# Attention with an adjacency bias: half of the keys' scores made with the keys on the partitions

## What was changed

A step (a "slot") is now one head of one tile of 128 queries for the row part, and there are 16 slots in a phase (a group of four heads by half of the queries), 8 phases in a batch, 1024 slots in all.

- Row part, per slot: the scores of all 1024 keys are still made (for the maximum), now on 96 partitions (three stacked parts in place of four) into one single-buffered PSUM tile. VectorE's instruction writes the 1024 results into a ring of SBUF rows (the upper 512 are overwritten later); ScalarE takes the exponent of the lower 512 keys alone; four blocks are transposed, and ScalarE brings them.
- Column part, per slot, 20 slots later: scores of 128 upper keys by 512 queries, one matmul on 98 partitions (`col_scores`). Two of the 98 rows bring in the row's maximum, which was transposed, stored to HBM and loaded into `q_st`. VectorE adds the transposed adjacency (`add_bias`), ScalarE takes the exponent of two slots in one instruction, and four 512-wide products per four slots need no transposes.
- The sums of the column half: GpSimd adds the 128x2048 tiles (`gather`), a matmul with ones sums over the partitions (unit `sum`), four transposes bring that to the queries (`sT`), VectorE inverts, and four more transposes (`rB`) bring the reciprocal back.
- v is made directly as keys by channels (24 matmuls of 256 columns for two tiles), without the transposes back. The normalisation moves from VectorE to GpSimd, except in the first batch. Adjacency is loaded in pieces, by rows and by columns.

```diff
-T_LAG = 10
-PV_LAG = 12
+PH = 2 * G
+SL = 16
+RT = 4
+CT = T - RT
+COL_AT = SL + LAG
+ROW_PV_AT = 9
+COL_PV_AT = COL_AT + 5
+STACK = 96
+DEPTH = STACK + 2
+PLACES = ((2, 2, 3, 3), (4, 4, 6, 6), (7, 7, 8, 8), (11, 11, 12, 12), (14, 14, 15, 15))
+UNITS_OF = (
+    ((("q", 1), 0), (("v", 0, 2), 0), (("q", 2), 0), (("v", 0, 3), 0), (("o", 0), -1)),
...
+    ((("k", 3, 0), 0), None, (("k", 3, 1), 0), None, None),
+    ((("q", 7), 0), None, (("q", 0), 1), None, None),
+    ((("k", 0, 0), 1), None, (("k", 0, 1), 1), (("v", 0, 0), 1), None),
+)
...
+        put((s,), ("m", (ph - 1) % PH), -1 if ph == 0 else 0)
+        put((s + 9,), ("sum", (ph - 2) % PH), -1 if ph < 2 else 0)
+        put((s + 10,), ("sT", (ph - 2) % PH), -1 if ph < 2 else 0)
+        put((s + 13,), ("rB", (ph - 2) % PH), -1 if ph < 2 else 0)
...
-        scores = psum("scores", [P, 2, N])
+        s1 = psum("s1", [P, 2, HN])
+        s2 = psum("s2", [P, 2, HN])
...
+                elif kind == "sum":
+                    wait(pe, acc_done, bb * TILES + (unit[1] + 1) * CT)
+                    for j in range(J):
+                        last = nc.tensor.matmul(side[j * HD:(j + 1) * HD, :], ones[:, :], acc[:, j, :], start=True,
+                                                stop=True, tile_position=(0, j * HD))
...
+            def row_scores(b, s):
...
+                wait(pe, max_done, b * SLOTS + s)
+                for c in range(2):
+                    mm = nc.tensor.matmul(s1[:, c, :], q_st[0:STACK, h % 4, j, tl * P:(tl + 1) * P],
+                                          k_st[0:STACK, g % 2, j, c * HN:(c + 1) * HN], start=True, stop=True)
+                mm.then_inc(s1_done, 1)
+            def col_scores(b, h, u):
...
+                wait(pe, biased, b * COLS + h * UN + u - 1)
+                nc.tensor.matmul(s2[:, u % 2, :], k_st[0:DEPTH, h // 2 % 2, j, mi * P:(mi + 1) * P],
+                                 q_st[0:DEPTH, h % 4, j, :], start=True, stop=True).then_inc(s2_done, 1)
+            def transposes(b, s):
+                wait(pe, row_exp, b * SLOTS + s + 1)
+                wait(pe, t_brought, b * SLOTS + s)
+                for mi in range(RT):
+                    mm = nc.tensor.transpose(blockT[:, mi * P:(mi + 1) * P], srow[:, s % 4, mi * P:(mi + 1) * P],
+                                             ident[:, :])
+                mm.then_inc(t_done, 1)
...
+            def col_products(b, first, last, h, i):
...
+                for j in range(J):
+                    mm = nc.tensor.matmul(o_acc[j * HD:(j + 1) * HD, h % 2, :], v(j), probs[:, i % 2, j, :],
+                                          start=False, stop=i == CT - 1, tile_position=(0, j * HD))
+                mm.then_inc(col_pv, 1)
...
+                    if s < SLOTS:
+                        row_scores(b, s)
+                    unit = col_unit(b, first, s, COL_AT)
+                    if unit:
+                        col_scores(*unit)
+                    place = in_pass(b, first, s - 2)
+                    if place:
+                        transposes(*place)
+                    tile = row_tile(b, first, s, COL_PV_AT)
+                    if tile:
+                        col_products(tile[0], first, last, *tile[1:])
+                    tile = row_tile(b, first, s, ROW_PV_AT)
+                    if tile:
+                        row_products(tile[0], first, last, *tile[1:])
+                    for _, u, off, p, e in here(s, first, last):
+                        side_part(b + off, u, p, e, index(b, first, last, u, off))
...
+            def row_step(b, s):
...
+                nc.vector.tensor_tensor_reduce(out=both, in0=s1[:, :, :], in1=adj_row[:, n % 2], scale=-2.0, scalar=BIG,
+                                               op0=ALU.add, op1=ALU.min, accum_out=row_max[:, h % 4, at:at + 1]
+                                               ).then_inc(max_done, 1)
+            def add_bias(b, h, u):
...
+                    wait(dve, acc_done, b * TILES + n - 1)
+                nc.vector.tensor_tensor(probs[:, u // J % 2, u % J, :], s2[:, u % 2, :], adj_col[:, n % 2, :], ALU.add
+                                        ).then_inc(biased, 1)
...
+            def gather(b, h, i, summed):
+                if i == 0:
...
+                    nc.gpsimd.tensor_copy(acc[:, :, :], probs[:, 0]).then_inc(acc_done, 1)
+                else:
...
+                    nc.gpsimd.tensor_tensor(acc[:, :, :], acc[:, :, :], probs[:, i % 2], ALU.add).then_inc(acc_done, 1)
```

More of the change, by code:

```diff
@@ L18 @@
 KC = D // P
[L19 to L21 removed]
+HN = N // 2
 EPS = 1e-5
@@ L24 @@
 BIG = 3.0e38
-T_LAG = 10
-PV_LAG = 12
[L29 to L32, removed]
-def plan():
[L36 to L63, removed]
@@ L66 @@
-PLAN = plan()
[L69 to L94, removed]
+PH = 2 * G
+SL = 16
+SLOTS = PH * SL
+RT = 4
+CT = T - RT
+UN = J * CT
+COLS = PH * UN
+TILES = PH * CT
+LAG = 4
+COL_AT = SL + LAG
+ROW_PV_AT = 9
@@ new lines, with put @@
+COL_PV_AT = COL_AT + 5
+STACK = 96
+DEPTH = STACK + 2
+TAIL = 38
+O_LOAD = (8, 10, 12, 20, 27, 33, 36, 42)
+O_END = (143, 145, 147, 149, 158, 159, 160, 163)
+O_END_LOAD = (138, 139, 140, 147, 149, 151, 153, 162)
+HT_AT = (84, 86, 91, 94, 100, 102, 108, 111)
+XN_LOAD = (72, 74, 76, 86, 88, 93, 96, 102)
+STATS_AT = (77, 79, 82, 89, 92, 96, 99, 105)
+PLACES = ((2, 2, 3, 3), (4, 4, 6, 6), (7, 7, 8, 8), (11, 11, 12, 12), (14, 14, 15, 15))
+UNITS_OF = (
[8 rows of a table added]
+)
+def plan():
+    rows = []
+    def put(slots, unit, off):
+        for p, s in enumerate(slots):
+            rows.append((s, unit, off, p, p == len(slots) - 1))
+    for ph in range(PH):
+        s = ph * SL
+        put((s,), ("m", (ph - 1) % PH), -1 if ph == 0 else 0)
+        put((s + 9,), ("sum", (ph - 2) % PH), -1 if ph < 2 else 0)
+        put((s + 10,), ("sT", (ph - 2) % PH), -1 if ph < 2 else 0)
+        put((s + 13,), ("rB", (ph - 2) % PH), -1 if ph < 2 else 0)
+        for place, item in zip(PLACES, UNITS_OF[ph]):
+            if item:
+                put([s + k for k in place], *item)
+    put((SLOTS - 2,) * 4, ("v", 0, 1), 1)
+    for t in range(T):
+        put((HT_AT[t],), ("hT", t), 1)
+    return sorted(rows, key=lambda r: r[0])
@@ new lines, in tail_plan, with units @@
+def tail_plan():
+    rows = [(128, ("m", PH - 1), 0, 0, True), (137, ("sum", PH - 2), 0, 0, True), (138, ("sT", PH - 2), 0, 0, True),
+            (141, ("rB", PH - 2), 0, 0, True), (153, ("sum", PH - 1), 0, 0, True), (154, ("sT", PH - 1), 0, 0, True),
+            (157, ("rB", PH - 1), 0, 0, True)]
+    for t in range(T):
+        for p in range(4):
+            rows.append((O_END[t], ("o", t), 0, p, p == 3))
+    return sorted(rows, key=lambda r: r[0])
+PLAN = plan()
+END = tail_plan()
+def units(first, last):
+    rows = [r for r in PLAN if not (first and r[2] < 0) and not (last and r[2] > 0)]
+    return rows + END if last else rows
@@ new lines @@
+UNITS = {(f, la): units(f, la) for f in (False, True) for la in (False, True)}
+RANK = {v: {(u, off): n for n, (u, off) in enumerate((u, off) for _, u, off, p, _ in rows if p == 0)}
+        for v, rows in UNITS.items()}
+SPLIT = ("hT", "k", "q", "m")
+SPLIT_RANK = {v: {x: n for n, x in enumerate(x for x in r if x[0][0] in SPLIT)} for v, r in RANK.items()}
+MID = (False, False)
+FIRST = (True, False)
+LAST = (False, True)
+HEAD = ([("hT", t) for t in range(4)] + [("k", 0, 0)] + [("hT", t) for t in range(4, T)]
+        + [("k", 0, 1), ("q", 0), ("v", 0, 0), ("v", 0, 1)])
@@ L180, in adj_gnn @@
         const_loaded = sem("const_loaded")
+        half_set = sem("half_set")
+        ones_set = sem("ones_set")
+        shift_set = sem("shift_set")
+        xh_loaded = [sem(f"xh_loaded{t}") for t in range(T)]
         w_arrived = {n: sem(f"w{n}_arrived") for n in "qkv"}
@@ L285, in bodies, with row_tile, col_unit @@
+        def row_tile(b, first, s, behind):
+            place = in_pass(b, first, s - behind)
+            if place and place[1] % 4 == 0:
+                return place[0], place[1] // SL, place[1] % SL // 4
+            return None
+        def col_unit(b, first, s, behind):
+            place = in_pass(b, first, s - behind)
+            return (place[0], place[1] // SL, place[1] % SL) if place else None
+        def bodies(eng, body):
             body(0, True, False)
@@ L288, in bodies, with here, ending, to_retire @@
             body(B - 1, False, True)
-            tail()
-        def units_ending(tick, first, last):
-            return [(g, u) for s, g, u, _, end in PLAN if s == tick and end and exists(g, u, first, last)]
+        def here(slot, first, last):
+            return [r for r in UNITS[first, last] if r[0] == slot]
+        def ending(slot, first, last):
+            return [(u, off) for _, u, off, _, e in here(slot, first, last) if e]
+        def to_retire(slot, first, last, shift):
+            return [x for x in ending(slot - 1, first, last) if (x[0][0] == "m") == shift]
@@ new lines, in slots_of, with room_count, head_bank, stack_before @@
```

(227 more changed lines are left out.)

921 lines of the change are left out of this document (396 added, 525 removed), and 4 rows, old and new, of the table UNITS_OF.

## What the kernel has to compute

```
h = relu(layernorm(x))                      # x: 8 x 1024 x 512, f32
q, k, v = h @ Wq.T, h @ Wk.T, h @ Wv.T      # 16 heads of 32
a = einsum('bhnd,bhmd->bhnm', q, k) * 512 ** -0.5 + (adj + adj)[:, None]
a = where(any(a != 0, axis=-1, keepdims=True), a, -inf)
p = softmax(a, axis=-1)                     # NaN becomes 0
out = x + (einsum('bhnm,bhmd->bhnd', p, v) as 8 x 1024 x 512) @ Wo.T
```

## The kernel as it stood

| | before |
|---|---|
| time, median of 2 runs | 3058.03 us (3056.96 to 3059.1) |
| profiled execution: its time; its span | 3053.76 us; 3051.9 us |
| TensorE matmul (PE) busy | 2887.2 us, 95% |
| TensorE weight load (PEld) busy | 2272.9 us, 74% |
| VectorE (DVE) busy | 2072.9 us, 68% |
| ScalarE (ACT) busy | 2085.9 us, 68% |
| GpSimd (POOL) busy | 51.5 us, 2% |
| chain that ended last | PE 81%, issue 8%, ACT 5%, DVE 4% |

### One profiled run, no edit

How to read it: one execution, slowest core, us unless ns; L and a number is a source line. 1 busy time by engine, 2 the same in 40 slices (tenths; PEclk the granted TensorE clock), 3 DMA queues, 4 the chain that set the end, 5 groups by cost and what they waited for, 6 DMA issues and landing times.

```text
span 3051.9 us, 83148 instructions
## 1 busy us (share of the span) xinstructions
PE 2887.2 (95%) x30272; PEld 2272.9 (74%) x30272; DVE 2072.9 (68%) x3781; ACT 2085.9 (68%) x3716; POOL 51.5 (2%) x132
## 2 busy tenths in 40 slices
PE   6999999999999999999899998999989999999998
PEld 4777777777677776777777777777776777777775
DVE  5667766777567775677756777567775677756774
ACT  4677756777567774777747776577765777657774
POOL 0000000000000000000000000000000000000000
PEclk8999999999999999999999999999999999999999
DMA  7333333224322243223432234322343233432221
GB/s 243 116 80 77 113 115 86 75 71 123 106 81 72 74 134 93 82 67 78 139 88 81 67 88 126 95 74 70 92 119 98 71 77 91 128 89 70 67 54 43
DMA packets 235489, 283.29 MB, mean 93 GB/s; under 512 B 38544, under 2 KB 133904, under 8 KB 234288
## 3 DMA queue, kind: packets, MB, share of 16 engines
q1 hardware_dynamic: 235056, 277.63, 32.6%
HBM read 120.19 MB, written 23.07 MB: 47 GB/s over the span
## 4 chain that ended last, share of the span: by engine, by line
PE 81%; issue 8%; ACT 5%; DVE 4%; SPq 1%; DMA 1%; ACTq 0%; DVEq 0%; POOL 0%; POOLq 0%
PE blockT L494 23%; PE side L464 17%; PE o_acc L504 16%; PE scores L529 15%; PE side L480 7%; ACT probs L650 3%; DVE probsT L819 2%; PE side L475 1%; PE scores L480 1%; ACT probsT L619 1%; SPq L331 1%; DVE hT_lo L706 1%; ACT part_hi L597 1%; ACT hT_hi L575 1%; ACT part_hi L608 0%
## 5 line engine op out<-in xcount | busy, mean ns | idle before, releaser
L810 DVE CUSTOM_DVE_ANT_0 scores<-scores,adj_sb 128x1024 f32<-128x1024 f32 x1024 | 1257.7, 1228 | 671.6 <-PE scores L529 666.4
L650 ACT ACTIVATE probs<-scores,neg_max 128x1024 f32<-128x1024 f32 x1024 | 1145.6, 1119 | 194.4 <-DVE neg_max L810 151.7
L494 PE MATMUL blockT<-ident,probs 128*128 128x128 f32 x8192 | 1177.7, 275 | 52.3 <-DVE probsT L819 47.5
L494 PEld LDWEIGHTS blockT<-ident,probs 128*128 128x128 f32 x8192 | 967.9, 141 | 319.2 <-DVE probsT L819 78.6
L619 ACT ACTIVATE probsT<-blockT 128x512 f32<-128x512 f32 x1280 | 757.3, 600 | 611.7 <-PE blockT L494 587.2
L529 PE MATMUL scores<-k_stack,q_stack 128*128 128x512 f32 x2048 | 736.6, 441 | 61.1 <-issue 26.8
L464 PE MATMUL side<-hT_hi,w_part 128*128 128x512 f32 x1488 | 622.9, 432 | 3.4 <-DMA w_part<-wv_split 3.4
L819 DVE COPY probsT<-blockT 128x512 f32<-128x512 f32 x768 | 525.8, 685 | 107.8 <-PE blockT L494 99.0
L504 PE MATMUL o_acc<-probsT,v_sb 128*32 128x128 f32 x16384 | 500.3, 274 | 0.0
L504 PEld LDWEIGHTS o_acc<-probsT,v_sb 128*32 128x32 f32 x16384 | 431.6, 110 | 62.3 <-issue 60.3
L529 PEld LDWEIGHTS scores<-k_stack,q_stack 128*128 128x128 f32 x2048 | 330.4, 190 | 197.7 <-issue 97.6
(11 more groups left out here) (62 smaller groups left out, 838.2 us busy)
## 6 DMA issues: line engine op xcount, KB each, us to landing
xbuf<-in_x SPq DMA_DIRECT2D x128, 256.0 KB, 3.2
adj_sb<-in_adj SPq DMA_DIRECT2D x64, 512.0 KB, 4.2
k_stack<-part_hi SPq DMA_DIRECT2D x504, 64.0 KB, 2.0
k_stack<-part_lo SPq DMA_DIRECT2D x504, 64.0 KB, 2.0
q_stack<-part_hi SPq DMA_DIRECT2D x504, 64.0 KB, 2.0
q_stack<-part_lo SPq DMA_DIRECT2D x504, 64.0 KB, 2.0
out<-xbuf SPq DMA_DIRECT2D x64, 256.0 KB, 2.1
w_part<-wk_split SPq DMA_DIRECT2D x31, 512.0 KB, 4.4
```

The lines of the kernel that those rows point to most:

```text
L494: last = nc.tensor.transpose(blockT[:, mi % 2, j * P:(j + 1) * P], probs[:, t % 2, j, mi * P:(mi + 1) * P], ident[:, :])
L650: nc.scalar.activation(probs[:, t % 2, j, :], scores[:, s % 2, :], ACT.Exp, bias=neg_max[:, g % 2, t * J + j:t * J + j + 1], scale=-1.0, a ...
L810: nc.vector.tensor_tensor_reduce(out=scores[:, s % 2, :], in0=scores[:, s % 2, :], in1=adj_sb[:, t, :], scale=-2.0, scalar=BIG, op0=ALU.ad ...
```

## Forecast, written ahead of the run

TensorE was taken to bound the kernel, busy for 95% of the span. Its sum falls by about 110 us to some 2945 us; a net 35 us of waiting added gives 2980 us, range 2860 to 3140 us.

## Timing with the edit

New time over old: 1.1209, so slower.

| | before | after |
|---|---|---|
| time, median of 2 runs | 3058.03 us | 3427.76 us (3425.3 to 3430.22) |
| ratio, 95% interval | | 1.1209 (1.1161 to 1.1257), slower |
| profiled execution: its time; its span | 3053.76 us; 3051.9 us | 3425.3 us; 3423.4 us |
| matmul busy; span less busy | 2887.2 us; 164.7 us | 2862.8 us; 560.6 us |
| mean granted clock of TensorE | 0.992 | 0.954 |

The account below looks back on a forecast made before the run.

Parts of the forecast that it names:

- TensorE's work falls by about 110 us: TensorE's sum: 405 us of transposes and 25 us for v's go, 260 us of score matmuls and 60 us of sums come.
- VectorE comes to about 2250 us and ScalarE stays near 2050 us, and neither limits: Sums of VectorE (526 us of copies lost, 707 us of additions gained) and ScalarE: both fit below 2900 us.
- The single-buffered row scores lose some 180 us where a slot has little for TensorE: Row-score loop of some 2.1 us binds in 3.5 slots per phase, 0.8 us each: 180 us.
- Net 35 us of added idle time: TensorE's waits: 180 us from the row-score loop, against it some of the 165 us idle today goes; net 35 us.
- The strongest way to the other side: VectorE's 0.7 us retiring delays next row scores: slots 3.0 us, not 2.8, near 3170 us; slower by over 2%: 0.22.
- GpSimd's additions would matter above some 9 us each: GpSimd's additions of 128x2048 tiles, no measured row: above some 9 us each they would also hold up the row scores.

## Looking back

### Why the prediction was wrong

The main cause of the slowdown is the handoff of the one PSUM bank that all side units (projections, output, sums, transposes of sums) share. With a second bank for them, taken from the row scores at the price of half of the scores, and the instructions of every engine as they were, the changed kernel took 3098.0 us in place of 3427.76: 330 us of the 370 us. With the single bank kept, but each unit retired first in the next slot, it took 3222.66 us. The kernel before has a single side bank too, but its table leaves ticks free between most units, and TensorE lost only 28 us before side units there. The change puts nine or so units into each phase of 16 slots, on slots 0, 2-3, 4-6, 7-8, 9, 10, 11-12, 13, 14-15. Most units therefore start in the slot after the one in which the unit before ended, and in that very slot ScalarE and VectorE retire it behind their own exponents and behind the 1.23 us bias-and-maximum instruction. TensorE works through its list in order and can't go round the wait. It summed to 312 us of idle time.

Point by point:

- *TensorE's work falls by about 110 us.* Right as work. With the side bank doubled TensorE is busy for 2749.3 us, against 2887.2 us before: 138 us less. In the changed kernel itself it is busy for 2862.8 us, only 24 us less, in part since more of it ran at the lower clock (end of this section). The forecast called 2945 us TensorE's own sum; that is the time before less 110 us, with the 165 us of idle time still in it.
- *VectorE comes to about 2250 us and ScalarE stays near 2050 us, and neither limits.* Right: 2215.3 and 2127.4 us, of 3423.4 us.
- *The single-buffered row scores lose some 180 us where a slot has little for TensorE.* The mechanism was there and the size near: TensorE waits 154 us for the row's maximum. But removing that alone gave only 20 us (3407.41 us), because the side bank held TensorE up next. Once finished units were retired first, the same edit gave 97 us (3222.66 to 3125.9 us).
- *Net 35 us of added idle time.* This is the step that failed. The idle time grew from 164.7 to 560.6 us, 396 us, eleven times the term. The term was 180 us for the loop of the row scores, less some 145 us of the idle time of before. By the waits of TensorE the runs show 154 us for the loop, only some 70 us of the old waits gone (for the copies of the transposed blocks and for the exponent), and two terms that the sum had at nothing: 284 us more before side units, and 33 us for v's weights at the start. The forecast priced each engine's work and one loop, and didn't ask how long the side bank stays taken after a unit's last matmul. The order of VectorE's list (bias and maximum, then the retiring) was in front of me; I counted it as a delay of the next row scores only.
- *The strongest way to the other side: the retiring between VectorE's two tasks holds up the next row scores, near 3170 us.* It named the right two instructions and the wrong waiter. Who waits is the next side unit: with the retiring put first on both engines, ahead of the bias and maximum, which starts that instruction later and by this rival should lose, TensorE's wait for the row's maximum stayed at 154 us, that before side units fell from 312 to 8 us, and the kernel took 3222.66 us, 205 us less.
- *GpSimd's additions would matter above some 9 us each.* They took 4.57 us, and with three of four cut to one element the kernel took 3417.71 us, within 0.3%. The Trainium skill's page "GPSIMD Engine Reference", section 3.1, gives 4497 ns for an f32 `tensor_tensor` of 2048 elements; the trace agrees, 4571 ns. The same page's section 1 names contention with VectorE for a 2-port mode of VectorE or two SBUF inputs; VectorE's two large instructions here have one input in PSUM, and they took 1224 and 684 ns with GpSimd's additions and without three of its four operations of a phase.
- *That the start and the end grow* was in no term. The first row scores begin at 79.1 us in place of 50.1, since ahead of them TensorE waits 33 us for v's split weights to go to HBM and back, and from the last row scores to the end it is 75.2 us in place of 46.1. That is 58 us, by the traces alone. In the kernel with two side banks start and end are still 49 us longer than before (79.7 and 65.4 us), and that is why it is 40 us slower although its 1024 slots take 2946.1 us against 2955.7. Inside these slots, with nearly every wait for the side bank gone, most of the 138 us of saved matmul time goes into the wait for the row's maximum (209 us in that kernel), and only 10 us remain as gain. No run undid the head or the tail by itself.

A part of the 330 us is TensorE's clock. With the same 22336 matmuls TensorE was busy for 2862.8 us in the changed kernel and for 2749.3 us with two side banks, while the granted clock rose from 0.954 to 0.975; the other 219 us of the span's 332 are idle time itself. How much of the 113 us is the clock was not isolated. An estimate from the two granted clocks: a share of 0.046 of 3423 us was withheld, 157 us, against 0.025 of 3091 us, 77 us, so the clock is at most some 80 us of the 113.

### What to carry to other kernels

Where in-order engines share one PSUM bank for a chain of units, price the handoff: from the last matmul of a unit, through everything that stands ahead of its retiring in the other engines' lists, to the first matmul of the next, and compare it with what TensorE has to do meanwhile. Units on adjoining slots need a second bank (330 us here, but the bank had to be taken from the row scores), or the retiring first in the lists (205 us here for an order alone, with 165 us of new waits for the bank of the transposes). And when a kernel has several single-buffered tiles, undoing one shows little until the tightest is gone: 20 us in one order of edits, 97 us in the other.

### What the runs showed of the hardware

An idle stretch of TensorE can be followed by one at the lower clock, and then costs more than itself. The windows view of the changed kernel (busy us of PE, PEld, DVE, ACT, POOL, then the granted clock, DMA share, GB/s):

```profile
1600.00:1605.00 5.00, 5.00 (x28) 4.13 (x26) 4.25 (x7) 3.71 (x8) 5.00 (x2) 1.00 0.02 3
1605.00:1608.00 3.00, 0.51 (x5) 0.28 (x4) 2.27 (x5) 2.32 (x5) 2.45 (x4) 1.00 0.66 227
1608.00:1616.00 8.00, 6.70 (x69) 4.74 (x69) 5.80 (x11) 5.90 (x12) 5.21 (x2) 1.00 0.60 164
1616.00:1617.00 1.00, 0.20 (x1) 0.20 (x2) 1.00 (x4) 0.86 (x3) 0.00 (x0) 1.00 0.52 121
1617.00:1620.00 3.00, 3.00 (x8) 2.37 (x8) 0.26 (x1) 1.06 (x1) 0.00 (x0) 0.53 0.75 171
```

The first idle stretch, 2.49 us, is followed by eight microseconds at the full clock. After a wait of 0.49 us at 1613 us and one of 1.61 us for the side bank at 1615 to 1617 us, the granted clock of 1617 to 1620 us is 0.53, nearly all at the lower level of 1.2 GHz. The timeline of the changed kernel has matmuls of the same form there and at the full clock:

```profile
1603.63 0.40 PE L530 MATMUL side<-hT_lo,w_q 128*128 128x512 f32 x1
...
1603.87 0.39 PE L530 MATMUL side<-hT_hi,w_q 128*128 128x512 f32 x1
...
1618.38 0.63 PE L530 MATMUL side<-hT_lo,w_q 128*128 128x512 f32 x1
...
1618.80 0.63 PE L530 MATMUL side<-hT_hi,w_q 128*128 128x512 f32 x1
```

Their starts are 0.24 us apart at the full clock and 0.42 us apart at the lower one, and VectorE idles for 3.52 us before the next row scores are there, which stand behind this late and slow unit. The Trainium skill's page "TensorE: Matmul & The Clock Gate", part 1, says that the gate is set by how busy TensorE has been recently; the trace agrees in kind. The kernels without the long waits before side units have the higher clocks: 0.971 with the retiring first, 0.975 with two side banks, 0.983 with the retiring first and the row scores doubled, against 0.954 as changed and 0.945 with the row scores doubled alone. The sum of idle time doesn't order them: span less busy is 541.7 us at 0.945 and 560.6 us at 0.954, 381.4 us at 0.983 and 341.9 us at 0.975. No run isolated which idle stretches lower the clock.
